# The loading stage merged into the first cross attention of a four-layer gated model

**Trace summary.** How to read it: one execution, slowest core, us unless ns; L and a number is a source line. 1 busy time by engine, 2 the same in 40 slices (tenths; PEclk the granted TensorE clock), 3 DMA queues, 4 the chain that set the end, 5 groups by cost and what they waited for, 6 DMA issues and landing times. The chain is left out here.

```text
span 2862.2 us, 63825 instructions
## 1 busy us (share of the span) xinstructions
PE 2660.0 (93%) x24701; PEld 2032.0 (71%) x24702; DVE 1580.4 (55%) x4316; ACT 1285.0 (45%) x2439; POOL 701.0 (24%) x1079
## 2 busy tenths in 40 slices
PE   7989999999996999998899779999899989969998
PEld 5855555555554888887778645555688878859998
DVE  4756777777772111887776457777322238851111
ACT  1236777777762221554435446665333334532221
POOL 1112332332321000110565432231100015641111
PEclk9999999999997999999899889999899999979999
DMA  8810000000002443850225411000211120035553
GB/s 315 309 35 3 3 3 3 3 3 3 3 3 79 157 147 121 315 218 10 104 74 154 125 51 33 26 26 4 72 57 59 60 81 1 23 135 188 177 181 120
DMA packets 136295, 249.38 MB, mean 87 GB/s; under 512 B 26716, under 2 KB 86364, under 8 KB 129632
## 3 DMA queue, kind: packets, MB, share of 16 engines
q1 hardware_dynamic: 114608, 185.11, 19.6%
q10 hardware_dynamic: 11536, 35.28, 3.2%
q0 software_dynamic: 9888, 25.38, 2.5%
HBM read 148.75 MB, written 97.75 MB: 86 GB/s over the span
## 5 line engine op out<-in xcount | busy, mean ns | idle before, releaser
L532 DVE TENSOR_REDUCE m0hnm<-banks 128x4 f32<-128x1024 f32 x256 | 313.5, 1225 | 157.0 <-PE banks L482 157.0
L553 ACT ACTIVATE m0hpT<-banks 128x1024 f32<-128x1024 f32 x256 | 262.3, 1024 | 181.6 <-PE banks L496 181.4
L482 PE MATMUL banks<-m0hk,m0hq 32*128 32x256 f32 x2048 | 290.5, 401 | 9.5 <-DVE m0hnm L532 8.4
L496 PE MATMUL banks<-m0hq,m0hk 32*128 32x256 f32 x2048 | 291.6, 401 | 1.4 <-ACT m0hpT L553 1.4
L482 PEld LDWEIGHTS banks<-m0hk,m0hq 32*128 32x128 f32 x2048 | 175.2, 184 | 98.5 <-DVE m0hnm L532 90.0
L556 ACT ACTIVATE a2hpT<-banks,A2low 128x512 f32<-128x512 f32 x256 | 162.1, 684 | 124.7 <-PE banks L496 124.7
L532 DVE TENSOR_REDUCE a2hnm<-banks 128x4 f32<-128x1024 f32 x128 | 156.8, 1225 | 97.8 <-PE banks L482 97.7
L496 PEld LDWEIGHTS banks<-m0hq,m0hk 32*128 32x128 f32 x2048 | 182.0, 185 | 3.4 <-issue 1.6
L482 PE MATMUL banks<-a2hk,a2hq 32*128 32x256 f32 x1024 | 146.9, 404 | 9.6 <-DVE a2hnm L532 8.3
L3257 PEld LDWEIGHTS banks<-E3xT,E3w 128*128 128x128 f32 x1248 | 146.7, 193 | 2.4 <-DVE E3xT L3181 0.5
L496 PE MATMUL banks<-a2hq,a2hk 32*128 32x256 f32 x1024 | 145.9, 401 | 2.3 <-ACT a2hpT L556 2.3
(11 more groups left out here) (494 smaller groups left out, 6078.5 us busy)
## 6 DMA issues: line engine op xcount, KB each, us to landing
E3w<-in_L_ffn_W_dram SPq DMA_DIRECT2D x39, 1024.0 KB, 4.8
slots<-A0pad SPq DMA_DIRECT2D x8, 4290.0 KB, 33.5
slots_x<-A1pad ACTq DMA_DIRECT2D x8, 4290.0 KB, 14.0
E0w<-in_L_ffn_fw_dram SPq DMA_DIRECT2D x64, 512.0 KB
E2w<-in_L_ffn_w_dram SPq DMA_DIRECT2D x16, 1024.0 KB
E1xin<-slots SPq DMA_DIRECT2D x71, 130.0 KB
m0hq<-m0hnmT SPq DMA_DIRECT2D x512, 1.0 KB
A2routed<-routed SPq DMA_DIRECT2D x16, 512.0 KB, 3.7
```

Of the source, the lines that this page charges most:

```text
L482: ins = pe.matmul(self.scores[:, j, tc], self.q[self.strip(half, j), u, e, c, chunk(tc)], self.k[self.strip(half, j), u, e, c], start=True ...
L496: ins = pe.matmul(self.turned[:, j, kc], self.k[self.strip(half, j), u, e, c, chunk(kc)], self.q[self.strip(half, j), u, e, c], start=True ...
L532: v.tensor_reduce(self.nm[:, n % 2, :, 16 * half:16 * half + 9:8].rearrange("p c g -> p g c"), self.scores, AX.X, ALU.max, negate=True).th ...
L553: ins = a.activation(dst, self.turned, ACT.Exp)
```

**Timings so far.**

- median of 3 runs: 2850.41 us (2848.49 to 2851.01)
- profiled execution, span: 2862.2 us
- mean granted TensorE clock: 0.962
- TensorE matmul busy: 2660.0 us (93%)
- VectorE busy: 1580.4 us (55%)
- ScalarE busy: 1285.0 us (45%)
- GpSimd busy: 701.0 us (24%)
- DMA: 249.38 MB, mean 87 GB/s

**Reference program.**

```python
def _L0_xattn_ref(q_in, k_v, Wq, bq, Wk, bk, Wv, bv):
    q = q_in @ Wq + bq
    k = k_v @ Wk + bk
    v = k_v @ Wv + bv
    sim = jnp.einsum('bid,bjd->bij', q, k) * 256 ** (-0.5)
    attn = jax.nn.softmax(sim, axis=-1)
    return jnp.einsum('bij,bjd->bid', attn, v)

x = x + jnp.tanh(g_xattn[0]) * _L0_xattn_ref(_layernorm(x, axis=-1), ctx_1024, ...)
x = x + jnp.tanh(g_ffn[0]) * _L0_ffn_ref(_layernorm(x, axis=-1), ...)
...
```

**Modification.**

`prepare` goes. Its loads, its constants, the tanh of the gates and the turning of the contexts are put into `layer0_attention`. SyncE sends x and context of batch 0, then the weights of the query side, then batch 1, the value weights and the gates, then all other batches, each to its final place: the contexts land in `n2T`, a tile that is free at that time, so no transfer waits for a buffer. Eight semaphores for each kind are used in turn, and a load waits for the one eight batches before. Contexts 0 and 1 are turned in the prologue, context b + 2 in slot b, and ScalarE evicts them to `ctxT`. The products read `ctxT` itself, so the copies to `cT` go, and the loop of slots is written out in full.

```diff
--- before.py
+++ after.py
-def prepare(nc, env, w, sem_):
...
-def slots(eng, slot):
-
-
-    for b in (-1, 0, 1):
-        slot(b, b % 2)
-    with eng.Fori(1, 6) as i:
-        for u in (0, 1):
-            slot(2 * i + u, u)
-    for b in range(12, B):
-        slot(b, b % 2)
 
@@ -248,6 +178,7 @@
 def layer0_attention(nc, env, w, sem_):
 
     scale = D ** -0.5
+    LD = 8
     with ExitStack() as ctx:
         sb = lambda n, s, d=F32: ctx.enter_context(nc.sbuf_tensor("A0" + n, s, d))
         bankA, bankB, bankC, bankD = ([env.bank(4 * u + j) for u in (0, 1)] for j in range(4))
@@ -266,16 +197,36 @@
                                       "along_mm", "along_rdy", "dot_rdy", "off_rdy", "nmx_rdy", "s_mm", "nm_rdy",
                                       "p_rdy", "rec_rdy", "ri_rdy", "pT_mm", "pT_rdy", "o_mm", "o_used"))
         pad, pad_rdy, empty = sb("pad", [P, 3, D + 4]), sem_("a0_pad_rdy"), sem_("a0_empty")
+        gates, ones = sb("gates", [P, 8]), sb("ones", [P, P])
+        ctx_in = env.n2T
+        ctx_ld, x_ld = ([sem_(f"a0_{n}{j}") for j in range(LD)] for n in ("ctx_ld", "x_ld"))
+        gates_in, tg_rdy, made, made_id, ctx_mm, ctx_rdy = (sem_("a0_" + n) for n in ("gates_in", "tg_rdy", "made", "made_id", "ctx_mm", "ctx_rdy"))
         block = ctx.enter_context(nc.Block())
 
         @block.sync
         def _(sp):
+            xv = w["x"].rearrange("b (c p) d -> p b c d", p=P)
+            cv = w["ctx_1024"].rearrange("b (c p) d -> p b c d", p=P)
+
+            def load(b):
+                if b >= LD:
+                    sp.wait_ge(x_ld[b % LD], 16 * (b // LD))
+                    sp.wait_ge(ctx_ld[b % LD], 16 * (b // LD))
+                sp.dma_start(env.x[:, b], xv[:, b]).then_inc(x_ld[b % LD], 16)
+                sp.dma_start(ctx_in[:, b], cv[:, b]).then_inc(ctx_ld[b % LD], 16)
+
+            load(0)
             load_weight(sp, wqT[:], w["L0_xattn_Wq"], q_in)
             load_weight(sp, wkT[:], w["L0_xattn_Wk"], q_in)
             sp.dma_start(bq[:], w["L0_xattn_bq"]).then_inc(q_in, 16)
             sp.dma_start(bk[:], w["L0_xattn_bk"]).then_inc(q_in, 16)
+            load(1)
             load_weight(sp, wv[:], w["L0_xattn_Wv"], w_in)
             sp.dma_start(bv[:], rows(w["L0_xattn_bv"])).then_inc(w_in, 16)
+            sp.dma_start(gates[:, 0:4], rows(w["g_xattn"])).then_inc(gates_in, 16)
+            sp.dma_start(gates[:, 4:8], rows(w["g_ffn"])).then_inc(gates_in, 16)
+            for b in range(2, B):
+                load(b)
             sp.wait_ge(pad_rdy, 3)
             for e in range(9):
                 empty_region(sp, w["slots1"], e, pad, empty)
@@ -283,28 +234,34 @@
 
         @block.gpsimd
         def _(g):
-            fr.root(g, 0, 0)
-            fr.root(g, 1, 1)
+            g.memset(env.eps5[:], 1e-5).then_inc(made, 1)
+            g.memset(env.mhalf[:], -0.5).then_inc(made, 1)
+            g.memset(ones[:], 1.0).then_inc(made, 1)
+            g.memset(env.eps6[:], 1e-6).then_inc(made, 1)
+            g.wait_ge(made, 4)
+            g.affine_select(out=env.ident[:], in_=ones[:], compare_op=ALU.is_equal, fill=0.0, base=0,
+                            pattern=[[-1, P]], channel_multiplier=1).then_inc(made_id, 1)
+            fr.rstd_of(g, 0, 0)
+            fr.rstd_of(g, 1, 1)
             g.memset(pad[:, :, 0:D], 0.0).then_inc(pad_rdy, 1)
             g.memset(pad[:, :, D:D + 2], 2.0 * B * S).then_inc(pad_rdy, 1)
             g.memset(pad[:, :, D + 2:D + 4], 0.0).then_inc(pad_rdy, 1)
-
-            def slot(b, u):
-                if live(b + 3):
-
-                    fr.rstd_of(g, b + 3, 1 - u)
-                    g.wait_ge(s_mm, b + 2)
-                    fr.context(g, b + 3, 1 - u)
-            slots(g, slot)
+            for b in range(2, B):
+                fr.rstd_of(g, b, b % 2)
 
         @block.vector
         def _(v):
             v.sem_inc(o_used, 2)
-            fr.stats(v, 0, 0)
-            fr.stats(v, 1, 1)
+
+            def stats(b):
+                v.wait_ge(x_ld[b % LD], 16 * (b // LD + 1))
+                fr.stats(v, b, b % 2)
+
+            stats(0)
             v.wait_ge(q_in, 64)
             v.tensor_copy(bk_all[:], bk[:].unsqueeze(2).broadcast_to([P, C, P])).then_inc(bk_rdy, 1)
             fr.normalised(v, 0, 0)
+            stats(1)
             fr.normalised(v, 1, 1)
             v.wait_ge(along_mm, 1)
             v.tensor_scalar(along[:], bankC[0].rearrange("p c d -> p (c d)")[:, 0:D], scale, None, ALU.mult)
@@ -334,14 +291,16 @@
                                                       accum_out=dot[:, nu, c:c + 1])
                     last.then_inc(dot_rdy, 1)
                 if live(b):
+                    if b == 0:
+                        v.wait_ge(tg_rdy, 1)
                     v.wait_ge(p_rdy, b + 1)
                     v.reciprocal(ri[:, u], rs[:, u]).then_inc(rec_rdy, 1)
                     v.wait_ge(rec_rdy, b + 1)
                     v.tensor_scalar(ri[:, u], ri[:, u], env.tg[:, 0:1], None, ALU.mult).then_inc(ri_rdy, 1)
                 if live(b + 3):
-                    fr.stats(v, b + 3, nu)
+                    stats(b + 3)
                 if live(n):
-                    if isinstance(b, int) and b == -1:
+                    if b == -1:
                         v.wait_ge(w_in, 32)
                     v.wait_ge(v_mm, n + 1)
                     for c in range(C):
@@ -357,14 +316,23 @@
                     v.scalar_tensor_tensor(off[:, nu], dot[:, nu], both[:], top[:, nu], ALU.add, ALU.add).then_inc(off_rdy, 1)
                     v.wait_ge(off_rdy, n + 1)
                     v.scalar_tensor_tensor(nm[:, nu], dot[:, nu], both[:], off[:, nu], ALU.add, ALU.subtract).then_inc(nm_rdy, 1)
-            slots(v, slot)
+            for b in range(-1, B):
+                slot(b, b % 2)
             add_up(B - 1, (B - 1) % 2)
 
         @block.scalar
         def _(a):
+            def context(b, bank):
+                a.wait_ge(ctx_mm, b + 1)
+                a.activation(env.ctxT[:, b], bank, ACT.Copy).then_inc(ctx_rdy, 1)
+
+            context(0, bankD[0])
             a.wait_ge(mix_mm, 1)
             a.activation(mix[:], bankC[1], ACT.Copy).then_inc(mix_rdy, 1)
             fr.turned(a, 0, 0)
+            context(1, bankD[1])
+            a.wait_ge(gates_in, 32)
+            a.activation(env.tg[:], gates[:], ACT.Tanh).then_inc(tg_rdy, 1)
 
             def slot(b, u):
                 n, nu = b + 1, 1 - u
@@ -373,16 +341,25 @@
                 if live(b):
                     a.wait_ge(pT_mm, b + 1)
                     a.activation(prT[:, u], bankC[u], ACT.Copy).then_inc(pT_rdy, 1)
+                if b >= 0 and live(b + 2):
+                    context(b + 2, bankC[nu])
                 if live(n):
                     a.wait_ge(nm_rdy, n + 1)
                     for c in range(C):
                         last = a.activation(pr[:, nu, c], bankB[nu][:, c], ACT.Exp, bias=nm[:, nu, c:c + 1],
                                             accum_out=rs[:, nu, c:c + 1])
                     last.then_inc(p_rdy, 1)
-            slots(a, slot)
+            for b in range(-1, B):
+                slot(b, b % 2)
 
         @block.tensor
         def _(pe):
+            def context(b, bank):
+                pe.wait_ge(ctx_ld[b % LD], 16 * (b // LD + 1))
+                transpose4(pe, bank, ctx_in[:, b], env.ident[:]).then_inc(ctx_mm, 1)
+
+            pe.wait_ge(made_id, 1)
+            context(0, bankD[0])
             pe.wait_ge(q_in, 64)
             product(pe, lambda m: bankC[1][:, m], lambda k, m: wqT[:, k, chunk(m)], lambda k: wkT[:, k]).then_inc(mix_mm, 1)
             for m in range(C):
@@ -403,10 +381,10 @@
                     pe.wait_ge(fr.xnT_rdy, n + 1)
                     product(pe, lambda m: bankB[nu][:, m], lambda k, m: mix[:, k, chunk(m)],
                             lambda k: fr.xnT[:, nu, k]).then_inc(q_mm, 1)
-                    if isinstance(b, int) and b == -1:
+                    if b == -1:
                         pe.wait_ge(w_in, 32)
-                    pe.wait_ge(fr.cT_rdy, n + 1)
-                    product(pe, lambda m: bankA[nu][:, m], lambda k, m: fr.cT[:, nu, k, chunk(m)],
+                    pe.wait_ge(ctx_rdy, n + 1)
+                    product(pe, lambda m: bankA[nu][:, m], lambda k, m: env.ctxT[:, n, k, chunk(m)],
                             lambda k: wv[:, k]).then_inc(v_mm, 1)
                 if live(b + 2):
                     if live(b):
@@ -415,17 +393,22 @@
                 if live(b):
                     pe.wait_ge(p_rdy, b + 1)
                     transpose4(pe, bankC[u], pr[:, u], env.ident[:]).then_inc(pT_mm, 1)
+                if b >= 0 and live(b + 2):
+                    if b >= 1:
+                        pe.wait_ge(pT_rdy, b)
+                    context(b + 2, bankC[nu])
                 if live(n):
                     pe.wait_ge(q_rdy, n + 1)
                     product(pe, lambda m: bankB[nu][:, m], lambda k, m: qT[:, nu, k, chunk(m)],
```

(7 more changed lines are left out.)

**Forecast.** TensorE was taken to set the stage's time, busy for all 20.00 of 20 us from 60 us on. The sum 2850.4 - 29.3 + 0.3 + 6.2 = 2827.6 us gave a forecast of 2828 us, range 2820 to 2838.

**Outcome.** Change in run time: -0.82%.

The changed kernel takes 2824.95 us in the median (2823.83 to 2828.73), the kernel before, run beside it, 2850.71 us. The ratio is 0.9918, with a 95% interval of [0.9905, 0.9932]: 25.8 us less, by the interval 19 to 27 us. A second comparison gave 2829.55 against 2853.33 us, ratio 0.9922 [0.9903, 0.9941]. The time falls in the range that was forecast, 2820 to 2838 us.

A forecast was written before the change was run, and what follows sets the result against it.

The forecast's parts named there:

- The first product 29.3 us earlier, at 6.8 us: Start of the first attention: bk issued near 3.3 us, plus 3.5 us to the first weight product, 29.3 us earlier.
- Context 1 turned in the prologue for 0.3 us, half hidden: Prologue: turning context 1 there, half hidden in a 0.78 us wait, costs some 0.3 us.
- Fourteen turns of 0.44 us on the path, 6.2 us: Loop of slots: 14 context turns added on TensorE, 0.44 us each, lengthen the path by 6.2 us.
- The copies on GpSimd and the eviction on ScalarE are off the path: Slots: the GpSimd copies were off the path, and so is the ScalarE eviction replacing them; no term in the sum.
- The fills of the expert slots don't bound the stage: First attention stage: the nine fills, ending near 130 us before, start earlier and don't bound it; no term.
- The rival: the longer program is fetched late while the fills hold DMA: Slots: TensorE stalls 2.1 us in each of 14, eating 29 us, giving 2857 us; held unlikely, slower overall 0.02.
- Full speed of the products reached late, as a risk: Start of the products: a clock rising late, products taking twice their later time; a milder loss, given no size.

**Why the prediction was right.**

The main cause is the overlap of the loads with the work. Before, no product of the first attention could start until all 8 MB of x and context were in; after, the query weights are among the first six transfers. With the changed kernel altered only so that TensorE waits for the last load, it took 2851.1 us against 2848.8 us for the kernel before (ratio 1.0006), so nothing of the 26 us was left. Its first product started at 32.99 us, against 7.32 us without that wait. Waiting for the loads is thus worth 25.7 us; 2.2 us more are left up to the 35.16 us of the kernel before, which issued its weights only after the loading stage and waited 5.9 us for bk. The Trainium skill, "DMA: Bandwidth & Descriptors", section "Rules for kernel authors", advises to issue a DMA early, do compute, and wait on its semaphore late. The trace agrees: the loads of later batches go on being issued until 26 us, and in the slots TensorE never waits for one.

The fairest pair of traces are two in which TensorE reached full speed equally soon, 4 us after its first product: the unchanged kernel in its second profile and the changed one in its first.

| | forecast | before | after | difference |
|---|---|---|---|---|
| first weight product starts | -29.3 | 35.16 | 7.32 | -27.84 |
| from it to the first batch's product | +0.3 | 7.43 | 7.52 | +0.09 |
| from there to the last update of x | +6.2 | 126.25 | 132.36 | +6.11 |
| end of the stage | -22.8 | 168.84 | 147.20 | -21.64 |

The pair was chosen for its equal start after the traces were read. Paired in every way, the two traces of each kernel give 20.1 to 27.6 us for the stage. Behind the stage the matched pair shows nothing: 2674.3 us of span remain before, 2674.9 us after.

- *The first product 29.3 us earlier, at 6.8 us.* Right in kind, 0.5 us off in place: 7.32 us (6.72 us in a second trace). From the issue of bk to the product it was 3.99 and 3.39 us in these two, where 3.5 was estimated. The rest of the difference to 29.3 us is the start before, which was 36.13 us in one trace and 35.16 us in the other.
- *Context 1 turned in the prologue for 0.3 us, half hidden.* It was hidden whole: from the turn of the first batch's rows to that batch's product it is 1.37 us before and 1.38 us after. The turn fills a wait of TensorE for the eviction of these rows, which fell from 0.78 to 0.34 us.
- *Fourteen turns of 0.44 us on the path, 6.2 us.* Confirmed three ways in traces: 6.11 us in the pair, 6.12 us saved when all turns were done ahead of the first product, 6.11 us more when each was done twice. In medians, the kernel that waits for all loads took 2851.12 us with the turns in the slots and 2845.33 us with all of them done first, 5.8 us less. The median with each done twice was 2836.35 us, some 5 us more than the turns account for; what its slower runs lost is open. TensorE was busy for 20.00 of 20 us from 60 and from 120 us on, so a turn added there was paid in full.
- *The copies on GpSimd and the eviction on ScalarE are off the path.* Confirmed: with the loop written out and the copies removed, but the loading stage kept, the kernel took 2850.1 us against 2848.8 us (ratio 0.9995), and the slots 126.25 us, as before. For the eviction: a second turn without a second eviction added as much (6.11 us) as was saved when turns and evictions both left the slots (6.12 us).
- *The fills of the expert slots don't bound the stage.* Confirmed: in the changed kernel DMA moves 32 GB/s from 120 to 140 us, so they are nearly over by 120 us, 27 us ahead of the end.
- *The rival: the longer program is fetched late while the fills hold DMA.* It didn't happen: with DMA at 388 GB/s TensorE was busy for 20.00 of 20 us from 60 us on.
- *Full speed of the products reached late, as a risk.* This is the step that the forecast did not size. It is a spread that both kernels have. Where the forecast took the first trace of the kernel before as typical, that trace was the unlucky one: half speed for about 15 us after the first product, against 4 us in the second trace of the same kernel, worth 4.98 us of the stage (138.66 against 133.68 us from the first product to the last update). The changed kernel had it for 4 and for some 9.6 us (139.88 and 142.03 us). That is why the first two traces differ by 27.6 us in the stage: 21.64 us as in the matched pair, 4.98 us of half speed, and 0.97 us by which the first product of the kernel before came later (36.13 against 35.16 us).

The sum of -22.8 us gave 2827.6 us and the forecast was 2828; 2824.95 and 2829.55 us were measured. The traces settle the stage at 21.6 us in the matched pair. That lies inside both intervals (19 to 27 us and 17 to 28 us); whether the medians, 25.8 and 23.8 us, hold a few microseconds more of a real effect, or more of the long half-speed starts on one side, the runs don't tell. That the forecast lies as near as 3 us to the first median owes something to luck.

**What to carry to other kernels.**

Merging away a stage that only loads gains at most the time by which its first consumer can start sooner. Find the smallest set of transfers that the first product needs, send it first, and let the rest land behind the work. Work moved out of such a stage into a loop in which one engine has no gap costs its full time there, so subtract it: here 6.1 of 27.8 us. When two traces differ by more than the sum of the parts, profile the unchanged kernel a second time before explaining the rest.

**What the runs showed of the hardware.**

- The time until TensorE runs at full speed varies between executions of one program. In the first trace of the kernel before, matmuls of 128x128 by 128x256 follow each other at 0.43 us (starts at 49.36, 49.79, 50.21 and 50.64 us); from 52.51 us on, eight of them take 1.73 us, 0.22 us each. The ratio is that of the two levels, 1.2 and 2.4 GHz, while the granted clock of the profile is 1.00 in both stretches. From the first product to the rise it took 4 or about 15 us in two traces of the kernel before (9 us with its loop written out), 4 or about 9.6 us in two traces of the kernel after, and 4 us or less in the three other experiments. In the long cases TensorE ran 3.6 us of products, then narrow matmuls and transposes, with no wait or one of 0.78 us, and the rise came just ahead of or within the products that followed. The Trainium skill, "TensorE: Matmul & The Clock Gate", "Part 1: The HAM clock gate", tells of a clock that is halved when TensorE idles and that comes back under sustained matmul; the factor of two and the direction agree with the traces. What decides between the early and the late rise is open. Each of the two kernels shows both, so neither the separate loading stage nor the merged prologue decides it. It also rose early in the one trace with a stream of transposes right ahead of the first product, and in the one with an idle of 27 us ahead of it.
- During the stream of context transposes in the kernel before, mostly with 0.3 to 0.4 us of waiting between groups of four, TensorE stayed at half speed for the whole 25 us (1.1 us a group, against 0.6 us in the slots). Whether the waits or the kind of instruction kept it there, no run tells.
- The last load of context was issued at 26 us and could be used at 33 us, 7 us later, behind a queue of 256 KB loads; bk, issued at 3.3 us, could be used after 4 us.
